# A later schedule for the last group's routing in a fused GNN + mixture-of-experts kernel

## The diff under test

Only the tables that say at which pair each piece of work stands are changed. The parts of a batch's routing (logits, chosen, places, slots) were in consecutive pairs, some two in one; they now stand one to a pair, mostly every second pair. The second batch's transposes come at pair 16 instead of 12. The four blocks of four sends come after the results of pairs 14, 16, 22 and 24 instead of 11, 13, 15 and 17. The late tile map is ready at pair 29 instead of 19, and `ends` (which lets SP write the pad blocks) at 23 instead of 15. The 16 additions of beta stand two pairs apart from pair 30 instead of three apart from pair 20. No instruction is added or removed.

```diff
-        LAST_T, LAST_GATE, LAST_COUNT, LATE_MAP = {8: 0, 12: 1}, {9: 0, 13: 1}, {11: 0, 15: 1}, 19
+        LAST_T, LAST_GATE, LAST_COUNT, LATE_MAP = {8: 0, 16: 1}, {9: 0, 17: 1}, {12: 0, 20: 1}, 29
         LAST_VECTOR = {2: ["stats 0"], 3: ["moments 0"], 4: ["stats 1"], 5: ["moments 1"],
-                       9: ["logits 0"], 10: ["chosen 0"], 11: ["places 0", "slots 0"],
-                       13: ["logits 1"], 14: ["chosen 1"], 15: ["places 1", "slots 1", "ends"],
-                       16: ["map 0"], 17: ["map 1"], 18: ["map 2", "map 3"], 19: ["map"]}
+                       9: ["logits 0"], 11: ["chosen 0"], 13: ["places 0"], 14: ["slots 0"],
+                       17: ["logits 1"], 19: ["chosen 1"], 21: ["places 1"], 22: ["slots 1"], 23: ["ends"],
+                       25: ["map 0"], 26: ["map 1"], 27: ["map 2"], 28: ["map 3"], 29: ["map"]}
         LAST_RSTD = {1: 0, 3: 1}
-        LAST_NORM, LAST_COPY, LAST_WEIGHT = {6: 0, 9: 1}, {8: 0, 12: 1}, {11: 0, 15: 1}
+        LAST_NORM, LAST_COPY, LAST_WEIGHT = {6: 0, 10: 1}, {8: 0, 16: 1}, {13: 0, 21: 1}
         PAD_ROUND = EARLY // (2 * SLOTS) - 1
-        LAST_SEND = {11: (0, 0, 4), 13: (0, 4, 8), 15: (1, 0, 4), 17: (1, 4, 8)}
-        ADD_BETA = range(LATE_MAP + 1, LATE_MAP + 1 + 3 * B, 3)
+        LAST_SEND = {14: (0, 0, 4), 16: (0, 4, 8), 22: (1, 0, 4), 24: (1, 4, 8)}
+        ADD_BETA = range(LATE_MAP + 1, LATE_MAP + 1 + 2 * B, 2)
```

## The program it belongs to

```python
x = x + gnn(layernorm(x), adj, nodemask)       # 16 batches x 512 nodes x 128, five GRU layers per batch
# mixture of experts: 16 experts, the best 2 of each token, F = 256
x2 = layernorm(x)
topk_vals, topk_idx = top_k(x2 @ gate_w + gate_b, 2)
topk_w = softmax(topk_vals)
h = relu(einsum('bsh,ehf->bsef', x2, w1) + b1)
expert_out = einsum('bsef,efh->bseh', h, w2) + b2
moe = sum(topk_w[..., None] * take_along_axis(expert_out, topk_idx), axis=2)
y = x2 + moe
out = x + (y - mean(y)) / sqrt(var(y) + 1e-5) * gamma + beta
```

## The kernel as it stood

| | |
|---|---|
| median of 3 runs | 851.68 us (850.59 to 851.8) |
| the profiled execution | 848.69 us, span 846.9 us |
| busy in the span | PE 791.4 us (93%), DVE 729.4 us (86%), ACT 520.2 us (61%), POOL 484.3 us (57%) |
| instructions | 15748 |

### Its profile

How to read it: one execution, slowest core, us unless ns; L and a number is a source line. 1 busy time by engine, 2 the same in 40 slices (tenths; PEclk the granted TensorE clock), 3 DMA queues, 4 the chain that set the end, 5 groups by cost and what they waited for, 6 DMA issues and landing times.

```text
span 846.9 us, 15748 instructions
## 1 busy us (share of the span) xinstructions
PE 791.4 (93%) x4542; PEld 654.9 (77%) x4542; DVE 729.4 (86%) x2311; ACT 520.2 (61%) x1028; POOL 484.3 (57%) x496
## 2 busy tenths in 40 slices
PE   6999999999999999999999999999999899999291
PEld 4777787787887788788788788788988789999130
DVE  5889989999989998998998998988897578887398
ACT  4776776685686686677668577565544344455064
POOL 3565528536634833842753563364777777777464
PEclk9999999999999999999999999999999899999697
DMA  9325101300300210220130000031323443331483
GB/s 314 133 75 175 50 1 39 112 1 27 124 1 17 83 53 7 75 70 1 36 116 1 26 27 0 14 96 55 96 80 90 129 115 101 89 101 57 157 300 139
DMA packets 55810, 67.40 MB, mean 80 GB/s; under 512 B 9259, under 2 KB 36625, under 8 KB 55600
## 3 DMA queue, kind: packets, MB, share of 16 engines
q1 hardware_dynamic: 46160, 48.70, 18.4%
q0 software_dynamic: 8704, 16.93, 5.6%
q10 hardware_dynamic: 864, 0.76, 0.3%
HBM read 44.12 MB, written 23.28 MB: 80 GB/s over the span
## 4 chain that ended last, share of the span: by engine, by line
PE 76%; DVE 9%; POOL 5%; issue 3%; DMA 3%; SPq 2%; ACT 1%; POOLq 0%; ACTq 0%; DVEq 0%
PE bank L586 11%; PE bank L588 10%; PE bank L587 10%; PE bank L601 8%; PE bank L604 8%; PE bank L621 4%; PE bank L809 3%; PE bank L678 2%; PE bank L663 2%; PE bank L679 2%; PE bank L773 2%; POOL result L562 2%; PE bank L642 2%; DVE stat L1308 1%; PE bank L758 1%
## 5 line engine op out<-in xcount | busy, mean ns | idle before, releaser
L465 POOL TENSOR_TENSOR halves<-h,halves 128x512 fp32r<-128x512 f32 x80 | 103.7, 1296 | 193.7 <-ACT halves L836 192.8
L480 POOL DMA_INDIRECT dispatched<-payload,slots x128 | 131.0, 1024 | 34.2 <-issue 33.0
L899 ACT ACTIVATE r_sb<-bank,bias_rz 128x512 f32<-128x512 f32 x80 | 54.8, 686 | 110.3 <-PE bank L588 110.3
L957 ACT ACTIVATE adj_raw<-bank 128x512 f32<-128x512 f32 x72 | 43.0, 597 | 100.3 <-PE bank L760 100.3
L586 PE MATMUL bank<-halves,w_hh_hi 128*128 128x512 f32 x240 | 95.4, 397 | 2.6 <-DVE w_fused_lo L1219 1.3
L836 ACT ACTIVATE halves<-bank 128x256 fp32r<-128x256 f32 (+1 forms) x188 | 93.1, 515 | 7.7 <-PE bank L737 7.0
L588 PE MATMUL bank<-halves,w_hh_hi 128*128 128x512 f32 x240 | 95.0, 396 | 0.0
L587 PE MATMUL bank<-halves,w_hh_lo 128*128 128x512 f32 x240 | 94.8, 395 | 0.0
L458 POOL TENSOR_TENSOR norm<-norm,exponent 128x4 f32<-128x4 f32 x48 | 63.1, 1314 | 47.7 <-DVE norm L1006 24.5
L601 PE MATMUL bank<-edges_all,halves 128*128 128x512 f32 x320 | 90.0, 403 | 0.0
L915 ACT ACTIVATE n_sb<-t_sb,cols 128x256 f32<-128x256 f32 x160 | 72.6, 501 | 24.1 <-DVE t_sb L1196 23.6
(11 more groups left out here) (215 smaller groups left out, 2278.1 us busy)
## 6 DMA issues: line engine op xcount, KB each, us to landing
adj_raw<-in_adj SPq DMA_DIRECT2D x16, 1024.0 KB, 5.2
adj_raw<-dispatched SPq DMA_DIRECT2D x120, 65.0 KB, 1.9
payload<-in_L_ffn_w SPq DMA_DIRECT2D x8, 512.0 KB, 4.0
edges_all<-result SPq DMA_DIRECT2D x16, 256.0 KB, 3.5
x<-in_x SPq DMA_DIRECT2D x1, 3072.0 KB, 13.1
dispatched<-payload,slots POOLq DMA_INDIRECT x128, 2.4
adj_raw<-result SPq DMA_DIRECT2D x8, 256.0 KB, 5.0
payload<-result SPq DMA_DIRECT2D x8, 256.0 KB, 5.1
```

Source lines behind the costliest of these rows:

```text
L465: pool.tensor_tensor(h_lo[s], h[s][:, :], h_hi[s].bitcast(FP32), ALU.subtract).then_inc(h_lo_ready, 1)
L480: pool.indirect_dma_start(out=dispatched[:, :], out_offset=bass.IndirectOffsetOnAxis(ap=slots[s][:, n:n + 1], axis=0), in_=payload[s][:, n ...
```

## A guess before measuring

The prediction took POOL, issuing indirect DMAs without rest, to bound the kernel. The 16 row sends are moved and not removed, so the sum was 0 us, plus or minus about 1 us: 851.6 us, range 849.2 to 854.0.

## On the chip

Change in run time: -0.16%.

The change makes the kernel a little faster: 849.0 us against 850.17 us (medians of 17 runs each), ratio 0.9984, 95% interval 0.9976 to 0.9991. The forecast was no change at 851.6 us.

A forecast was written before the change was run, and what follows sets the result against it.

The forecast's parts named there:

- POOL's end sets the end: Pair 11 to the last send: POOL issues 138 sends back to back in 179.1 us, and the last stage waits for them.
- the sum is 0: POOL's queue: the 16 row sends, 20 us, are moved, not removed; the same 47 pairs are left at 670 us.
- PE gets a lead: PE and DVE lose less in pairs 9 to 19; pair 36's rows come some 6 us earlier.
- a cost that the forecast had as noise: POOL's sends that take 1.43 us instead of 0.97 us fall elsewhere: plus or minus about 1 us.
- over 0.2% would need shorter sends: Whole kernel: faster by over 0.2% only if sends get shorter; chance of faster 0.17.
- The way to slower that was named: Pairs 12 to 14: POOL could wait for PE, 2.5 us in all, 854.2 us; chance of slower 0.20.

## Review

### Why the prediction was wrong

**That POOL's end sets the end, before as after, was read from one execution that happened to have it so; this is the step that failed.** Of the 2.6 us between the forecast, 851.6 us, and the measured 849.0 us, 1.4 us are its starting point, a median of three runs (851.68 us) that came down to 850.17 us over 17, and 1.2 us are the gain that it put at 0. The forecast was: POOL issues one send after another from pair 11 to the last pair, the change takes no send away, so the sum is 0. The traced execution, 848.69 us, was one of the fastest of the kernel before. In two others, of 852.11 and 853.68 us, POOL waits 5.8 and 5.9 us in gaps between its sends, nearly all from pair 33 on, because PE delivers late; the stretch from its first result send to its last end is 215.1 and 215.25 us there, and was 212.4 us in the one forecast from. That one had itself only about 1.1 us to spare: pair 67's result was ready at 778.84 us and sent at 779.97 us. The forecast noted that PE gained and POOL was bound, but not how thin the margin was between them, though it had both paces: PE's 2.67 us a pair is slower than POOL's 2.55 us, so that POOL's backlog shrinks with every pair.

**The main cause of the gain is that PE no longer sets the end.** With 6.4 us of useless PE work in the middle of the pairs the kernel before rises from 850.63 to 858.43 us, the changed one from 849.0 to 849.65 us only. And with the additions of beta left out of both (the result then lacks beta), so that no send on POOL waits for one of them, the kernel before takes 850.59 us and the changed one 845.48 us (ratios to the unaltered kernel before 1.0004, interval 0.9990 to 1.0019, and 0.9928, interval 0.9903 to 0.9953): some 5 us (5.1 us by the medians, 5.8 us by the time from POOL's first result send to its last) are what the later schedule is worth by itself, and in the trace of the first POOL waits 6.4 us for results, in that of the second 0.2 us.

**That PE gets a lead was forecast rightly, and about in its size.** Pair 36's rows were to come some 6 us earlier, once all rows are sent; they came 7.2 us earlier than in the execution of 848.69 us (674.10 against 681.29 us) and 8.9 us earlier than in the one of 852.11 us (682.95 us). SP writes the pad blocks between the loads, two pads and two loads in some 3.3 us a pair against PE's 2.67 us, so PE rides on SP's queue until the pads are out. With the row sends later, POOL sends pair 16's results, which pair 28's slot waits for, sooner (its last send ends at 633.0 us, and at 644.3 us in the execution of 848.69 us before the change), the pads begin at 639.8 us (before the change: 647.8 us in that execution, 646.9 us in the one of 852.11 us), and pair 36's loads, which wait for the last of them, are no longer behind them but behind the last row sends. The row sends alone, moved without the routing, brought pair 36's rows to 678.06 us. About 3 us of the lead are lost again by pair 67, whose result is ready 4.2 us sooner than in the execution of 848.69 us (774.60 against 778.84 us): after 2.97 us without work PE runs at 0.50 of its clock from 674 to 680 us, 11 matmuls in 2 us instead of 20, which makes 2.7 us (an estimate from these counts), and that execution of the kernel before kept 1.00 there.

**Most of that gain is given back to a cost that the forecast had as noise.** It allowed about 1 us either way for sends of 1.43 us instead of 0.97 us. They are no noise: a send that starts in the first 0.5 us or so of one of DVE's 16 additions of beta waits for it and takes up to 1.5 us. In the traced execution of the changed kernel 11 additions in a row, from 696 to 750 us, each hold a send, and the sends from pair 11 on take 4.1 us more in all than at 0.97 us each; without the additions the changed kernel takes 845.48 instead of 849.0 us, and the trace shows why: POOL hardly has a gap in either, and from its first result send to its last it takes 209.3 instead of 212.9 us. In the kernel before the additions cost nothing that can be measured (850.59 us without them), as POOL has gaps there to lose them in. So of some 5 us won 3.5 us are held, and the 1.2 us measured (ratio 0.9984) are about what is left. The forecast's remark that over 0.2% would need shorter sends holds: the one kernel that gained more, by 0.72%, is the changed one without the additions, in which no send is held.

**The way to slower that was named is real, but the change avoids it.** POOL was to run dry in pairs 12 to 14 once the first block of row sends is later, 2.5 us in all. With the sends alone moved it did, for 3.0 us, and that kernel took 850.92 us: no gain. In the changed kernel, with the routing spread as well, POOL has no such gap (all idle times over 0.30 us add up to 0.1 us from pair 11 on). So the later sends need the spread; the spread without the later sends was not run.

**What stays open.** The kernel before with nothing changed but the additions, every second pair from pair 30, measured 849.70 us (ratio 0.9982, 0.9970 to 0.9995), although its trace shows PE setting the pace as in the kernel before (POOL waits 5.9 us between its sends, and only 0.5 us are held). The place of the additions isn't needed for the gain, since the changed kernel with them back in their old place takes 849.23 us (0.9982, 0.9968 to 0.9997); whether it helps by itself, and how, these runs don't show. Where the executions of the kernel before part is shown in part. Counted from POOL's first result send, pair 36's rows come after 101.3 us in the one of 848.69 us and after 103.1 and 103.4 us in those of 852.11 and 853.68 us; PE waits 0.96 us for them in the first and 2.53 and 2.29 us in the others, and only in the others does its clock fall to 0.50 behind that wait (0.83 on average from 680 to 690 us, against 1.00). Why the rows come later there stays open, and so does the later start of POOL's sends in the slowest (581.71 against 579.87 us), which lies ahead of the pairs.

### What to carry to other kernels

Where two engines run at almost the same pace (2.67 and 2.55 us a pair here), measure the slack between them at the end of the stage, result ready against result sent, and set it beside the spread of single executions: a slack of 1 us in one trace of a kernel that spreads over 5 us doesn't tell which engine sets the end. Some useless work on one engine tells: here 6.4 us of it showed in full in one kernel (7.8 us) and hardly in the other (0.65 us). And before an engine that has become the limit is called full, look at how its instructions' durations are spread: the sends that were held here cost 3.5 us, and that is what is next to be had.

### What the runs showed of the hardware

A send on POOL (an indirect DMA, whose row numbers and rows lie in SBUF) is held by DVE's additions of beta, both of whose inputs lie in SBUF, in a very regular way. The addition and the send in the timelines of the kernel before, then of the changed one:

```profile
711.14 0.68 DVE L1289 TENSOR_TENSOR x<-x,beta_sb 128x512 f32<-128x512 f32 x1
```

```profile
711.21 1.46 POOL L562 DMA_INDIRECT result<-n_sb,adj_raw  x1 [0.30 <-issue]
...
735.66 1.40 POOL L562 DMA_INDIRECT result<-z_sb,adj_raw  x1 [0.30 <-DVE z_sb L1284]
...
743.75 0.97 POOL L562 DMA_INDIRECT result<-n_sb,adj_raw  x1 [0.30 <-issue]
```

```profile
712.36 0.68 DVE L1289 TENSOR_TENSOR x<-x,beta_sb 128x512 f32<-128x512 f32 x1
```

A send that starts 0.07 us into an addition takes 0.49 us longer (711.21 us), one 0.11 us into it 0.45 us (712.47 us after the change), one 0.13 us into it 0.43 us (735.66 us, the addition starts at 735.53 us): each ends 1.53 us after the addition's start. One that started 0.03 us ahead of it (743.75 us, addition at 743.78 us) takes 0.97 us, and those that start over 0.55 us into one take 0.97 to 0.99 us. The additions hardly notice: they take 0.67 to 0.69 us, but for four in all traces that start together with a send or just behind it, which took 0.72 us (0.00 us behind it), 0.71 us (0.01 us) and twice 0.70 us (0.02 us), so that each ends 0.72 us after the send's start. Where another send and addition started together, the send was held (1.53 us). One row send doesn't fit: it starts 0.06 us ahead of an addition and takes 1.57 us (657.84 us, in the changed kernel with the additions in their old place).

The Trainium skill, SBUF — State Buffer, section "Who interferes with whom", says that a DVE instruction with two SBUF inputs contends with a GpSimd instruction that reads SBUF, and that issue order decides who blocks. This case's traces agree for the result sends, which are held when they come second and not when they come first (1.46 against 0.97 us); for an addition that comes second they show 0.04 us at most (0.72 against 0.68 us); and the one row send of 1.57 us, which came first, doesn't agree.

Since the additions come at DVE's pace and the sends at POOL's, which is a little faster, one hold brings a later send back to about the same place in the next addition: 5.42 us from one addition to the next (696.05 to 750.26 us in ten steps), against four sends 1.276 us apart, 5.10 us, so 0.32 us of hold each time would keep them in step. That fits the 11 additions in a row that hold a send, with 0.18 to 0.45 us each, 0.30 us on average; that the step keeps itself was not tried by itself.
